# A fused attention and feed-forward layer on eight cores: part of the transposes moves from TensorE to the DMA crossbar

## What was changed

Query groups of heads 0 to 12 are transposed by a DMA issued from SP (`turn=True`: the crossbar's transpose) from `avn` into a new buffer `avT`; the job that is left multiplies by the gate, from SBUF, and is due 7 steps later (there are two steps in a unit; it was 3). Heads 13 to 15 stay on TensorE. A pair of `avn`/`avT` buffers is reused two groups later; if the gate job of that group is not yet popped when it is needed, jobs are popped until it is. In the output projection each row tile but the last is transposed by one DMA right after its normalisation; `h2_turn` is left for the last tile.

```diff
--- before.py
+++ after.py
@@ -86,7 +86,8 @@
         self.put(eng, fn, waits, s, 1)
         return out
 
-    def dma(self, chan, dst, src, waits=()):
+    def dma(self, chan, dst, src, waits=(), turn=False):
+
         lane = self.lanes[chan][self.turn[chan]]
         self.turn[chan] = (self.turn[chan] + 1) % len(self.lanes[chan])
         w = list(waits)
@@ -94,7 +95,8 @@
             w.append((lane, lane.val))
         lane.val += 16
         out = (lane, lane.val)
-        self.put(chan[0], lambda e: e.dma_start(dst, src), w, lane, 16)
+        self.put(chan[0], (lambda e: e.dma_start_transpose(dst, src)) if turn
+                 else (lambda e: e.dma_start(dst, src)), w, lane, 16)
         return out
 
     def finals(self):
@@ -132,7 +134,7 @@
     WD = ([165888 + 2048 * i for i in range(12)]
           + [196448 + 2048 * i for i in range(8)] + [156672, 158720])
     F_AT = [160768, 162816]
-    P_AT, AVN_AT, ABSQ_AT = 175104, 181248, 182784
+    P_AT, AVN_AT, ABSQ_AT, AVT_AT = 175104, 181248, 182784, 185088
     H1B = 36864
     KOFF = {"kT": 0, "qT": 4608, "Bb": 9216, "M": 13824, "tanh": 18432,
             "V": 23040}
@@ -158,7 +160,7 @@
     FFO = 78848
     WD = [136192 + 2048 * i for i in range(22)]
     F_AT = [181248, 183296]
-    P_AT, AVN_AT, ABSQ_AT = 181248, 187392, 105472
+    P_AT, AVN_AT, ABSQ_AT, AVT_AT = 181248, 187392, 105472, 188928
     H1B = 107520
     KOFF = {"kT": 0, "qT": 8192, "Bb": 11776, "M": 15360, "tanh": 18944,
             "V": 22528}
@@ -191,6 +193,7 @@
         self.h1_v, self.h1_s, self.h1_tr = {}, {}, {}
         self.p_tok, self.av_tok, self.avn_tr, self.gat_tok = {}, {}, {}, {}
         self.o_done = range(14)
+        self.avt_free = {}
         self.small, self.now, self.rested, self.n_close = [], 0, 0, 0
         self.ring, self.ring_at = [4, 5, 6, 7], 0
 
@@ -226,6 +229,8 @@
         self.P = [sb(f"P{i}", [128, 512], BF16, r.P_AT + 1024 * i)
                   for i in range(PRING)]
         self.avn = [sb(f"avn{i}", [128, 3, 128], BF16, r.AVN_AT + 768 * i)
+                    for i in range(2)]
+        self.avT = [sb(f"avT{i}", [128, 3, 128], BF16, r.AVT_AT + 768 * i)
                     for i in range(2)]
         self.absq = sb("absq", [128, NT], BF16, r.ABSQ_AT)
         self.xin = self.k["xin"]
@@ -678,7 +683,7 @@
         k = self.n_close
         self.n_close += 1
         rc, avn = self.k["rc"][k % 2], self.avn[k % 2]
-        while k >= 2 and k - 2 not in self.avn_tr:
+        while k >= 2 and k - 2 not in self.avt_free:
             self.small.pop(0)[3]()
         v = self.bank(b, 129 * n).rearrange("p (t c) -> p t c", c=129)
         tr = q.do("V", lambda e: e.reciprocal(rc[:, 0:n], v[:, :, 128]), [t])
@@ -688,18 +693,34 @@
             [tr, self.avn_tr[k - 2] if k >= 2 else None])
         self.bf[b] = [ev]
 
+        c = slice(128 * x, 128 * (x + n))
+        th, avT = self.th[h % 2], self.avT[k % 2]
+        if h < H - 3:
+            self.avn_tr[k] = q.dma("Y", avT[:, 0:n, :],
+                                   avn[:, 0:n, :].rearrange("p t c -> p (t c)"),
+                                   [ev, self.avt_free.get(k - 2)], turn=True)
+
+            def job():
+                tg = q.do("V", lambda e: e.scalar_tensor_tensor(
+                    self.gat[:, h, c].rearrange("p (t c) -> p t c", c=128),
+                    th[:, c].rearrange("p (t c) -> p t c", c=128), 1.0,
+                    avT[:, 0:n, :], ALU.add, ALU.mult),
+                    [self.avn_tr[k], self.tok["th", h]])
+                self.avt_free[k] = self.gat_tok[h] = tg
+            self.small.append(("v", h, self.now + 7, job))
+            return
+
         def job():
             for i in range(n):
                 t = self.tr(self.bank(5)[:, 64 * i:64 * i + 64].bitcast(BF16),
                             avn[:, i, :], [ev] + self.bf[5], tok=(i == n - 1))
             self.avn_tr[k] = t
-            c = slice(128 * x, 128 * (x + n))
-            th, src = self.th[h % 2], self.bank(5, 64 * n).bitcast(BF16)
+            src = self.bank(5, 64 * n).bitcast(BF16)
             tg = q.do("V", lambda e: e.scalar_tensor_tensor(
                 self.gat[:, h, c], th[:, c], 1.0, src, ALU.add, ALU.mult),
                 [t, self.tok["th", h]])
             self.bf[5] = [tg]
-            self.gat_tok[h] = tg
+            self.avt_free[k] = self.gat_tok[h] = tg
         self.small.append(("t", h, self.now + 3, job))
 
     def pop_small(self):
@@ -917,9 +938,7 @@
                 order = [(kc, c) for kc, c in order
                          if c < 2 or kc not in self.o_done]
             done = {}
-            for n, (kc, c) in enumerate(order):
-                if t == 2 and n == 2 * KC:
-                    self.h2_turn(0, 4)
+            for kc, c in order:
                 if t == 0 and c == 0:
                     self.cast_to("wo", kc)
                     if kc % 3 == 2 and self.small:
@@ -937,8 +956,6 @@
             self.tok["o_end"] = done[1] if t else done[3]
             if t in (1, 2):
                 self.cast_to(("wg", "wu")[t - 1], 0)
-            if t > 1:
-                self.h2_turn(t - 1, 4 * ((t - 1) % 2))
             self.o_norm(t, sb, done)
 
     def o_norm(self, t, sb, done):
@@ -973,6 +990,10 @@
             bias=m3[:, 4:5]), w)
         self.h2_ok[t] = th
         self.spill[t] = q.dma("Y", self.d["y2"][t], xb[:, :], [ty])
+        if t < r.NQ - 1:
+            tr = q.dma("Y", self.h2T[:, :, 128 * t:128 * t + 128], h2[:, :],
+                       [th], turn=True)
+            self.h2_tr[t] = self.h2_ev[t, 0] = self.h2_ev[t, 1] = tr
         if t + 2 < r.NQ:
             self.load_xb(t + 2, [self.spill[t], th])
 
@@ -1068,7 +1089,7 @@
             if n == turn_at:
                 self.h2_turn(r.NQ - 1, 0)
             self.ffn_act(i, g, ready)
-        self.tok["o_rest"] = [self.h2_tr[r.NQ - 1], *self.spill.values()]
+        self.tok["o_rest"] = [*self.h2_tr.values(), *self.spill.values()]
         self.ring, self.ring_at = [0, 1, 2, 3, 4, 5, 6, 7], 2 * ni
         for i in range(ni):
             self.ffn_one(i, ng - 1)
```

## What the kernel has to compute

```python
x = x + layernorm(attn(layernorm(x)))     # causal attention, 16 heads of 128, gated
x = x + layernorm(ffn(layernorm(x)))      # gate/up to 5632, silu, down, row scales
# attn, per head h:
#   q, k, v = h1 @ Wq.T, h1 @ Wk.T, h1 @ Wv.T
#   av   = softmax(causal(q @ k.T / sqrt(128))) @ v
#   out  = av * sigmoid(q @ gate_w.T + gate_b)
# attention output = concat(out) @ Wo.T
```

## Where the time went without the edit

| what | value |
|---|---|
| time, median of 3 | 1708.99 us (1708.89 to 1710.48) |
| profiled execution | 1707.6 us, span 1705.8 us (core 7, role B) |
| spans of A cores 0, 2, 4, 6 | 1703.7, 1704.7, 1703.3, 1703.3 us |
| spans of B cores 1, 3, 5, 7 | 1703.3, 1705.7, 1704.8, 1705.8 us |
| PE busy (core 7) | 1653.5 us, 97% |
| DVE, ACT busy | 657.6 us (39%), 459.9 us (27%) |
| DMA | 89 GB/s in the mean |
| chain that ended last | PE 91%, DVE 4%, issue 2%, DMA 1%, ACT 1% |

### Profiler output for the unedited kernel

The page is one execution under the profiler, slowest core; times in us unless marked ns, Lnnn a source line. Parts: engine busy times, 40 slices in busy tenths (PEclk is TensorE's granted clock), DMA queues, the critical chain, the costliest instruction groups (busy, mean ns, idle before and its releaser), DMA issues.

```text
span 1705.8 us, 29447 instructions; the slowest of 8 cores (1703.3 to 1705.8 us)
## 1 busy us (share of the span) xinstructions
PE 1653.5 (97%) x11631; PEld 1053.4 (62%) x11631; DVE 657.6 (39%) x1406; ACT 459.9 (27%) x724; POOL 127.5 (7%) x245
## 2 busy tenths in 40 slices
PE   3899999999999999999999999999999999999997
PEld 2656666666666666665445555555555557888854
DVE  5946565655655656562662111111111110121135
ACT  3744444444444444444222111111111110000012
POOL 0000000000000000000000000000000021111100
PEclk9999999999999999999999999999999999999999
DMA  9832222222131313034338544454545477555557
GB/s 240 242 56 51 51 38 51 38 39 50 26 63 26 63 26 51 1 62 112 148 125 153 87 87 87 87 92 82 94 80 91 82 126 123 91 93 90 91 142 232
DMA packets 44065, 152.13 MB, mean 89 GB/s; under 512 B 5136, under 2 KB 6288, under 8 KB 39312
## 3 DMA queue, kind: packets, MB, share of 16 engines
q0 software_dynamic: 34704, 102.81, 35.5%
q1 hardware_dynamic: 9216, 47.33, 8.5%
HBM read 238.24 MB, written 14.68 MB: 148 GB/s over the span
## 4 chain that ended last, share of the span: by engine, by line
PE 91%; DVE 4%; issue 2%; DMA 1%; ACT 1%; DVEq 0%; ACTq 0%; SPq 0%
PE psum L359 91%; DVE st L389 2%; DMA xin<-x_l 1%; PE psum L364 1%; DMA b_yb<-y_d 0%; DVE psum L638 0%; DVE b_xb L956 0%; ACT mv L372 0%; DVE mv L391 0%; ACT b_h1b L425 0%; DVEq L1338 0%; DVE b_yb L1225 0%; DVE mv L376 0%; ACT b_yb L1219 0%; ACT b_h1T L453 0%
## 5 line engine op out<-in xcount | busy, mean ns | idle before, releaser
L359 PE MATMUL psum<-b_h2T,b_fw 128*128 128x384 bf16 (+1 forms) x2752 | 521.1, 352 | 0.0
L359 PEld LDWEIGHTS psum<-b_h2T,b_fw 128*128 128x128 bf16 x2752 | 269.2, 98 | 251.1
L359 PE MATMUL psum<-b_h1T,b_wb 128*128 128x512 bf16 (+1 forms) x1536 | 387.1, 370 | 0.4 <-DVE b_Bb L557 0.4
L645 ACT ACTIVATE b_P<-psum 128x512 bf16<-128x512 f32 (+1 forms) x368 | 217.9, 592 | 382.6 <-DVE psum L638 312.1
L638 DVE TENSOR_TENSOR psum<-psum,b_Bb 128x512 f32<-128x512 f32 (+2 forms) x480 | 236.3, 511 | 133.0 <-PE psum L359 130.2
L359 PE MATMUL psum<-b_wb,b_h1T 128*128 128x256 bf16 x2048 | 271.2, 274 | 0.0
L359 PE MATMUL psum<-b_wd,b_hdn 128*128 128x256 bf16 (+1 forms) x2200 | 268.5, 285 | 0.0
L359 PEld LDWEIGHTS psum<-b_wd,b_hdn 128*128 128x128 bf16 x2200 | 215.3, 98 | 53.2
L1046 DVE SCALAR_TENSOR_TENSOR b_hdn<-psum,cf,b_sg 128x512 bf16<-128x512 f32 (+1 forms) x88 | 60.2, 684 | 463.3 <-PE psum L359 462.0
L359 PEld LDWEIGHTS psum<-b_wb,b_h1T 128*128 128x128 bf16 x2048 | 193.6, 98 | 28.9
L359 PEld LDWEIGHTS psum<-b_h1T,b_wb 128*128 128x128 bf16 x1536 | 141.2, 98 | 105.1 <-issue 0.8
(11 more groups left out here) (84 smaller groups left out, 856.4 us busy)
## 6 DMA issues: line engine op xcount, KB each, us to landing
b_fw<-wg_d POOLq DMA_DIRECT2D x43, 512.0 KB, 5.3
b_fw<-wu_d POOLq DMA_DIRECT2D x43, 512.0 KB, 6.1
b_wd<-wd_d POOLq DMA_DIRECT2D x66, 256.0 KB, 3.7
xin<-x_l SPq DMA_DIRECT2D x15, 1024.0 KB, 7.8
b_wb<-wv_d POOLq DMA_DIRECT2D x16, 512.0 KB, 7.2
b_wb<-wk_d POOLq DMA_DIRECT2D x16, 512.0 KB, 5.9
b_wb<-wq_d POOLq DMA_DIRECT2D x16, 512.0 KB, 5.2
b_xb<-x_l SPq DMA_DIRECT2D x7, 1024.0 KB, 5.3
```

The source lines that it names most:

```text
L359: return self.q.do("T", lambda e: e.matmul(out, lhsT, rhs, start=start, stop=stop, skip_group_check=True), waits, tok)
L645: te = self.q.do("S", lambda e: e.activation(p[:, 0:128 * n], self.bank(b, 128 * n), ACT.Exp, scale=CSC), [ta, self.av_tok.get(gi - PRING)])
```

## Measured

About level: a run takes 0.49% less time than it did.

| | before | after |
|---|---|---|
| time, median of 7 | 1709.33 us (1708.74 to 1837.48) | 1703.07 us (1699.88 to 1895.19) |
| ratio to before | 1 | 0.9951, 95% interval 0.9938 to 0.9965 |
| profiled execution, span | 1707.6, 1705.8 us | 1699.88, 1698.3 us |
| spans of B cores 1, 3, 5, 7 | 1703.3, 1705.7, 1704.8, 1705.8 us | 1697.6, 1698.3, 1695.8, 1696.4 us |
| spans of A cores 0, 2, 4, 6 | 1703.7, 1704.7, 1703.3, 1703.3 us | 1688.1, 1690.8, 1685.9, 1686.8 us |

The kernel became 0.49% faster, some 8.4 us (0.0049 x 1709). A cores gained 14 to 17 us and B cores 6 to 9, so B sets the end alone now.

A forecast was written before the change was run, and what follows sets the result against it. TensorE was taken to bound the kernel where the change acts, with B setting the end: B gains 12 to 18 us from removed transposes, less 1 to 2 us for VectorE standing, giving 1695 us, range 1689 to 1704 us.

The forecast's parts named there:

- The main cause of the gain: 150 to 912 us on core 7: TensorE hardly ever waits, so removing transposes gains B 12 to 18 us.
- The price of an avn transpose: Attention on a B core: 91 transposes removed at 0.066 to 0.126 us each, a gain of 6.0 to 11.5 us.
- The row tiles: Output projection on a B core: 96 transposes of h2 removed at 0.066 us each, a gain of 6.3 us.
- the reason given: B's attention: third group forces the first's gate job; transposes over about 4 us make VectorE stand once per head.
- the route to the other side: B's attention: transposes queue behind weight loads, VectorE stands 4 us or more in 13 heads, about 1720 us; slower 0.10.
- The size of that loss: B's attention: 1 to 2 us taken off for VectorE standing with scores behind it; PE has two units of slack.

## Review

### Why the prediction was right, and where its sum was off

1695 us was predicted, in a range of 1689 to 1704; the kernel took 1703.07 us (0.49% less than before, about 8.4 us, where 14 were forecast). Range and direction held, but the time lies 1 us inside the slow end of the range. The main cause of the gain is the one named: TensorE hardly ever waits in these stages, so the transposes taken from it shorten the kernel, and B, with 187 fewer against A's 245, sets the end. Taking them off gained 11.5 us on a B core (5.1 in attention, 6.4 in the output projection): 187 at 0.056 us are 10.5, and 1.1 is a wait of TensorE that went with them. Late landings gave back 1.3 to 1.8. With only the row tiles moved the kernel took 0.30% less, with only the query groups moved also 0.30%, and with both 0.49%.

- **The price of an avn transpose was mis-sized.** The sum allowed 0.066 to 0.126 us each, the upper end being busy time over count. A head of B became 45.09 - 44.70 = 0.39 us shorter for seven transposes, 0.056 each, and with each transpose done twice in the kernel before, a head took 0.39 us more. So 91 of them are 5.1 us, not 6.0 to 11.5. Busy time counts the tail of each short run that the next matmul overlaps. The trace before had the price in its timeline: three avn transposes start at 286.87 us and the next matmul at 287.04, 0.17 us for three. (The Trainium skill, "TensorE: Matmul & The Clock Gate", Part 4: PE-mode transpose, gives about 275 ns for a transpose inside a kernel. The one of this trace lasts 219 ns, and neither is what it costs in a full stream.)

```profile
286.87 0.33 PE L364 MATMUL psum<-cb,b_avn 128*128 128x128 bf16 x3
...
287.04 0.82 PE L359 MATMUL psum<-b_wb,b_h1T 128*128 128x256 bf16 x6
```

- **The row tiles came out as forecast, in part by luck**: 96 x 0.066 = 6.3 us expected, again busy time over count, and 5.5 + 0.9 = 6.4 us measured in the output projection and its handover. A run of sixteen holds TensorE's stream for only 0.89 us (the next matmul starts at 826.01 us behind transposes that start at 825.12), 0.056 each, so 96 are 5.4. The other 1.1 us is a wait that the sum did not have: TensorE stood at the first of these runs until VectorE had freed the PSUM banks that the transposes write to, and with a DMA in their place it goes on with the projection. The DMAs land in about 4.4 us (6.0 at most on core 3), and no engine is seen to wait for one. What the prediction lacked besides is that gate and up then wait for early weight loads, 0.7 us on core 3 and up to 2.0 us in other runs. It comes with the row tiles (absent with the query groups alone, present with the row tiles alone); why is not settled.
- **VectorE does stand in its queue with the scores behind it, but not for the reason given.** The prediction took it that the third group, closing right after the second and 4 us after the first, would force the first group's gate job while its transpose was on the way. It never waited for that: the first group closes 6 us before the second, and its transpose, after at most 4.9 us, has landed by then. (The third group is one tile, so 26 of the 39 transposes are of 96 KB and 13 of 32 KB, not all of 96 as the prediction had it; nothing hangs on it.) What stood was the second group's own gate job, due 7 steps after its closing, in the odd heads: two weight loads of 0.5 MB are issued some 3 us before that closing, and the transpose lands after 4.6 to 8.3 us in place of 2.3. VectorE then stood up to 3.6 us, four or five times on each B core. That is the route to the other side, which the prediction priced at landings of 8 us in every head; they came in one.
- **The size of that loss was right, by coincidence.** It was taken at 1 to 2 us, from a wait in every head, and was 1.3 to 1.8 us of a B core's attention, nearly all after head 11. With the gate multiply moved five steps back on B, and nothing else, all four B cores took 677.0 us of attention (678.6 and 678.8 on the two cores of the changed kernel whose clock held) and the kernel 0.65% less than before, with transposes that landed as late as 8.9 us.
- **Not in the sum: the clock.** In the profiled execution the slowest core was granted 0.92 and 0.90 of its clock in two stretches of 10 us with TensorE busy throughout, which cost it 1.8 us. All four cores of its die had the first dip, so it was no matter of one core's waits. Before, no B core's clock fell in attention, and in five of the six kernels of the experiments none did. The runs do not show that the change brings it. In the sixth, the same program as the changed kernel but for the recorded place of its weight loads, the fall was of another kind and does hang on the transposes: it came as TensorE went on after standing 2.10 us for work held up by a transpose that landed after 9.1 us, and cost 1.7 us more.

On the slowest core (core 3, 7.4 us shorter) the terms are 5.1 and 6.4 us of transposes gained, and 1.5 to VectorE's standing, 1.8 to the clock and 0.8 at gate and up given back. (They add up to 7.4; until attention and behind the last matmul the core differs by +0.5 and -0.7, which the sum leaves out.) Of the 6.6 us between the 14 forecast and these 7.4, the avn price explains 3.7 (8.8, the middle of its bounds, less 5.1), and the clock and the late weights 2.6.

### What to carry to other kernels

Price the work that you take from a full engine by the distance between the starts of its neighbours in the timeline, not by busy time over count, and look for a wait that goes with it. When a result comes back by DMA, look for the transfers released by the same engine at about the same place, and put the step that waits on an in-order engine beyond the worst landing, not the median: here 12 steps in place of 7 won back all of that loss. And moving a DMA's place in the program moves nothing when its queue is held by a semaphore.

### What the runs showed of the hardware

- A crossbar transpose of 96 KB between SBUF buffers mostly lands in 2.3 us when no load of its core is in flight (up to 5.3 at times), one of 512 KB in 4.4 us. It moves in packets of some 242 bytes (25376 packets for 6.14 MB). SyncE takes 1.17 us to issue one of 96 KB or 32 KB (median), where it takes 0.33 us for a plain store of 1 MB.
- The same transpose behind 1 MB of casting loads took up to 9.1 us.
- The granted clock fell for a few microseconds with TensorE busy before and after, and came back by itself: on all four cores of one die (0.91 to 0.92 in a stretch of 10 us), and later on two of them (0.90).
- It also fell to 0.50, the 1.2 GHz level, as TensorE went on after standing 2.10 us; after standing 1.78 us on another core it held.
- 128-column transposes pass TensorE at 0.056 us each, in attention in ones and threes as in rows of sixteen (0.89 us; a granted clock of 1.00, so the 2.4 GHz level), though each is 0.219 us long in the records.
